# Routed chunks' copies and low parts, and attended heads' copies, given to other engines

## The diff under test

In the routed stage VectorE makes the low parts of chunks 0, 2, 4, 6, 8, 9 (before: 3, 5, 8, 9) and GpSimd those of 1, 3, 5, 7. The square of chunk 8 goes from ScalarE to GpSimd. VectorE copies `cwT` from PSUM in place of ScalarE. ScalarE makes the high parts of chunks 0 and 1 ahead of the copies of layer two's values, and these copies are spread over the loop of the routed chunks. In layer two's attention ScalarE copies the attended heads of items 0 to 5, ahead of its exponential of the same slot; VectorE keeps those of items 6 and 7. In layer one VectorE copies all, as before.

```diff
--- before.py
+++ after.py
@@ -48,8 +48,8 @@
 CF = CR + CS
 ROUTED_SCALE = 2.5
 RING0S = 4
-F0_LOW_ON_DVE = (3, 5, CF - 2, CF - 1)
-SQ_ON_POOL = (1, 3, 5, CF - 1)
+F0_LOW_ON_DVE = (0, 2, 4, 6, CF - 2, CF - 1)
+SQ_ON_POOL = (1, 3, 5, CF - 2, CF - 1)
 KEYS_IN_ROUTER = {1: 8, 3: 13, 5: 15}
 LAG0 = 3
 
@@ -85,6 +85,11 @@
 
     pair, half, bp = j // 4, j % 4 // 2, j % 2
     return pair, half, bp, PAIR * pair + bp
+
+
+def attended_on_act(L, j):
+
+    return L == 1 and j < ITEMS - 2
 
 
 def second_half(b):
@@ -1093,6 +1098,10 @@
                 if 2 <= k < ITEMS + 2 and (L, k) != (0, 2):
                     weights_T(L, k - 2)
                 before_exp(k)
+                if 2 <= k < ITEMS + 2 and attended_on_act(L, k - 2):
+                    act.wait_ge(X[L]["pv_psum"], k - 1)
+                    half, bp = of_item(k - 2)[1:3]
+                    S_.copy(oT[:, half * HALF:(half + 1) * HALF, bp], by_batch(bank(6, P, BANK), HALF)).then_inc(X[L]["oT_sb"], 1)
                 if (L, k) == (0, 1):
                     for n in range(2):
                         values(0, n, values_bank(0, n))
@@ -1177,20 +1186,17 @@
                         keys_ahead(i + 1)
                     if i not in SQ_ON_POOL:
                         f0_square(i)
-                for n in range(3):
-                    values(1, n, values_bank(1, n))
-                act.wait_ge(F["cwT_psum"], 1)
-                S_.copy(cwT[:], bank(7, LOW + NE, TOK)).then_inc(F["cwT_sb"], 1)
                 act.wait_ge(F["sq"], squares_before(CS)[0])
+                act.wait_ge(F["sq_pool"], squares_before(CS)[1])
                 f0_hi(0)
+                f0_hi(1)
+                values(1, 0, values_bank(1, 0))
                 f0_relu(CF - 1)
-                act.wait_ge(F["sq_pool"], squares_before(CS)[1])
-                f0_hi(1)
                 for i in range(CS, CF):
                     act.wait_ge(F["weighted"], i - CS + 1)
                     f0_hi(i)
-                    if i == CS:
-                        values(1, 3, values_bank(1, 3))
+                    if i - CS < 3:
+                        values(1, i - CS + 1, values_bank(1, i - CS + 1))
                 act.wait_ge(F["down"], CF)
                 for pr in range(NPAIR):
                     ts = slice(pr * PW, (pr + 1) * PW)
@@ -1449,7 +1455,7 @@
                         maxima(L, k)
                     below_maxima(L, k)
                 fill(k, True)
-                if 2 <= k < ITEMS + 2:
+                if 2 <= k < ITEMS + 2 and not attended_on_act(L, k - 2):
                     attended(L, k - 2)
                 for b in WO_SLOTS.get(k, ()):
                     updated(L, b)
@@ -1599,12 +1605,15 @@
 
                 next_keys()
                 router(next_keys)
+                low(0)
+                dve.wait_ge(F["cwT_psum"], 1)
+                V.tensor_copy(cwT[:], bank(7, LOW + NE, TOK)).then_inc(F["cwT_sb"], 1)
                 for i in range(CS, CF):
                     dve.wait_ge(F["bc_psum"], i - CS + 1)
                     dve.wait_ge(F["sq"], squares_before(i + 1)[0])
                     dve.wait_ge(F["sq_pool"], squares_before(i + 1)[1])
                     V.tensor_tensor(hidden0(i), hidden0(i), bank(2 + i % 2, P, TOK), ALU.mult).then_inc(F["weighted"], 1)
-                    if f0_low_on_dve(i - 1):
+                    if i > CS and f0_low_on_dve(i - 1):
                         low(i - 1)
                 if f0_low_on_dve(CF - 1):
                     low(CF - 1)
@@ -1880,12 +1889,12 @@
                     pool.wait_ge(F["router"], KEYS_IN_ROUTER[i])
                 G.tensor_tensor(hidden0(i), hidden0(i), hidden0(i), ALU.mult).then_inc(F["sq_pool"], 1)
 
-            for i in SQ_ON_POOL[:-1]:
+            for i in SQ_ON_POOL[:-2]:
                 f0_square(i)
             pool.wait_ge(F["cw"], 1)
-            f0_low(0)
+            f0_square(CF - 2)
+            f0_low(1)
             f0_square(CF - 1)
-            f0_low(1)
             for i in range(CS, CF):
                 if not f0_low_on_dve(i):
                     f0_low(i)
```

## The computation

```python
x = x + _L0_xattn_ref(_layernorm(x), ctx_768, ...)     # 32 x 128 x 128, context 32 x 77 x 96
x = x + _L0_ffn_ref(_layernorm(x), ...)                # routed
x = x + _L1_xattn_ref(_layernorm(x), ctx_768, ...)
x = x + _L1_ffn_ref(_layernorm(x), ...)                # 8 experts, hidden 512

def _xattn_ref(x, context, Wq, Wk, Wv, Wo, bo):         # 16 heads of 64
    q = split_heads(x @ Wq); k = split_heads(context @ Wk); v = split_heads(context @ Wv)
    sim = einsum('bhid,bhjd->bhij', q, k) * 64 ** -0.5
    attn = softmax(sim)
    out = einsum('bhij,bhjd->bhid', attn, v)
    return merge_heads(out) @ Wo + bo

def _L0_ffn_ref(...):
    topk_idx, topk_w = _router(x2, gate_w, bias_e)      # 4 of 16 experts, in 2 of 4 groups
    combine = zeros(T, 16).at[rows, topk_idx].add(topk_w)
    for wu, wd, cw in experts:                          # hidden 64 each
        acc += cw[:, None] * (relu2(x2 @ wu.T) @ wd.T)  # relu2(t) = relu(t) ** 2
    return acc + relu2(x2 @ shared_up.T) @ shared_down.T   # hidden 256
```

## Where the time went without the edit

| | |
|---|---|
| time, median of 3 | 224.78 us (224.62 to 226.16) |
| the profiled execution: time, span of the slowest core | 223.96 us, 222.1 us |
| spans of the 8 cores | 219.6 to 222.1 us |
| busy: PE, DVE, ACT, POOL | 199.6, 164.7, 129.1, 84.1 us (90%, 74%, 58%, 38%) |
| chain that ended last | PE 62%, DVE 17%, ACT 7%, issue 5%, DMA 4%, POOL 3% |

### Its profile

How to read it: one execution, slowest core, us unless ns; L and a number is a source line. 1 busy time by engine, 2 the same in 40 slices (tenths; PEclk the granted TensorE clock), 3 DMA queues, 4 the chain that set the end, 5 groups by cost and what they waited for, 6 DMA issues and landing times.

```text
span 222.1 us, 3909 instructions; the slowest of 8 cores (219.6 to 222.1 us)
## 1 busy us (share of the span) xinstructions
PE 199.6 (90%) x1385; PEld 165.6 (75%) x1385; DVE 164.7 (74%) x338; ACT 129.1 (58%) x249; POOL 84.1 (38%) x102
## 2 busy tenths in 40 slices
PE   4769999999999999678988889969898999999994
PEld 1559966789888887455566779758797989868884
DVE  0166989777875898419567996865869998999882
ACT  2126775665652689926345754444187689967750
POOL 0030724244231023356147666665111707944110
PEclk9758999999999999979999999988999999999999
DMA  5997650000060000000035212303300000000001
GB/s 96 231 232 161 182 167 0 4 0 4 0 189 3 0 3 0 0 0 1 0 71 156 94 33 64 94 4 94 96 3 0 0 0 3 0 3 0 1 0 47
DMA packets 15289, 11.33 MB, mean 51 GB/s; under 512 B 3541, under 2 KB 13327, under 8 KB 15271
## 3 DMA queue, kind: packets, MB, share of 16 engines
q1 hardware_dynamic: 15271, 11.10, 19.1%
HBM read 10.83 MB, written 0.26 MB: 50 GB/s over the span
## 4 chain that ended last, share of the span: by engine, by line
PE 62%; DVE 17%; ACT 7%; issue 5%; DMA 4%; POOL 3%; SPq 1%; DVEq 0%; ACTq 0%; POOLq 0%
PE banks L74 12%; PE banks L76 11%; PE banks L75 11%; PE banks L543 6%; PE banks L513 5%; PE banks L495 5%; DMA x<-in_x 4%; PE banks L437 3%; DVE x_mx L1411 2%; DVE f_hl L1714 2%; DVE x_prob L1418 2%; POOL f_hl L1875 2%; DVE x_rs L1424 1%; PE banks L605 1%; DVE bn L1383 1%
## 5 line engine op out<-in xcount | busy, mean ns | idle before, releaser
L1846 POOL TENSOR_TENSOR x_prob<-x_prob,x_ri 128x308 f32<-128x308 f32 x32 | 21.9, 705 | 33.9 <-DVE x_ri L1426 33.9
L1714 DVE TENSOR_TENSOR f_hl<-f_h,f_hh 128x512 fp32r<-128x512 f32 x32 | 31.2, 985 | 2.4 <-ACT f_hh L1287 1.8
L1280 ACT ACTIVATE f_h<-banks,f_cols 128x256 f32<-128x256 f32 (+1 forms) x48 | 24.5, 546 | 10.0 <-PE banks L76 9.7
L1839 POOL TENSOR_TENSOR f_w_l<-raw,f_w_h 128x512 fp32r<-128x512 f32 x16 | 21.1, 1324 | 11.9 <-ACT f_w_h L1056 11.9
L74 PE MATMUL banks<-f_hh,f_w_h 128*128 128x256 f32 (+1 forms) x58 | 20.6, 355 | 4.2 <-POOL f_hl L1875 1.7
L1090 ACT COPY x_pT<-banks 77x512 f32<-77x512 f32 x32 | 17.1, 583 | 7.5 <-PE banks L495 7.4
L74 PE MATMUL banks<-xh,f_w_h 128*128 128x256 f32 (+1 forms) x58 | 19.8, 342 | 0.3 <-issue 0.3
L495 PE MATMUL banks<-ident,x_prob 128*77 128x128 f32 x128 | 18.5, 286 | 1.4 <-POOL x_prob L1846 1.1
L75 PE MATMUL banks<-f_hl,f_w_h 128*128 128x256 f32 (+1 forms) x58 | 19.5, 337 | 0.0
L76 PE MATMUL banks<-f_hh,f_w_l 128*128 128x256 f32 (+1 forms) x58 | 19.4, 335 | 0.0
L75 PE MATMUL banks<-xl,f_w_h 128*128 128x256 f32 (+1 forms) x58 | 19.3, 333 | 0.0
(11 more groups left out here) (241 smaller groups left out, 514.6 us busy)
## 6 DMA issues: line engine op xcount, KB each, us to landing
raw<-in_L_ffn_W SPq DMA_DIRECT2D x8, 512.0 KB, 3.8
wo<-in_L_xattn_Wo SPq DMA_DIRECT2D x2, 512.0 KB, 8.1
raw<-in_L_xattn_Wk SPq DMA_DIRECT2D x2, 384.0 KB, 6.7
raw<-in_L_xattn_Wv SPq DMA_DIRECT2D x2, 384.0 KB, 7.5
raw<-in_L_xattn_Wq SPq DMA_DIRECT2D x2, 256.0 KB, 8.0
f_h<-in_L_ffn_up_w SPq DMA_DIRECT2D x1, 512.0 KB, 7.9
f_h<-in_L_ffn_down_w SPq DMA_DIRECT2D x1, 512.0 KB, 5.7
raw<-in_L_xattn_Wq SPq DMA_DIRECT2D x1, 512.0 KB, 7.4
```

Of the source, the lines that this page charges most:

```text
L1280: last = S_.activation(h1[:, s % RING1, hs], bank(s % 2, P, hs.stop - hs.start, hs.start), ACT.Relu, bias=cols[:, c:c + 1])
L1714: V.tensor_tensor(hl1[:, b], h1[:, b], hh1[:, b].bitcast(F32), ALU.subtract).then_inc(M["h_lo"], 1)
L1839: G.tensor_tensor(lo[0:rows, ws], raw[0:rows, s, piece * BANK:(piece + 1) * BANK], hi[0:rows, ws].bitcast(F32), ALU.subtract).then_inc(RAW ...
L1846: G.tensor_tensor(prob[:, j % 3, hs], prob[:, j % 3, hs], ri[:, j % 2, hs].unsqueeze(2).broadcast_to([P, HALF, NK]), ALU.mult).then_inc(X[ ...
```

## Forecast, written ahead of the run

The prediction took serial hand-offs through ScalarE and GpSimd to bound the routed stage, and VectorE early, then TensorE, layer two. Its sum was 224.8 - 4.1 - 0.6 = 220.1 us; it stated 220.2 us, range 218.2 to 222.7.

## On the chip

Change in run time: -2.6%.

| | before | after |
|---|---|---|
| time, median (runs) | 225.25 us (4) | 219.46 us (4), 218.17 to 220.32 |
| ratio, 95% interval | | 0.9735 (0.9672 to 0.9799) |
| profiled execution, spans of the 8 cores | 219.6 to 222.1 us | 214.5 to 217.4 us |
| busy DVE, ACT, POOL | 164.7, 129.1, 84.1 us | 163.8, 131.1, 83.3 us |

The kernel is faster by 2.65%, about 6 us. The busy times hardly moved; the waits between the engines did.

What follows compares the result with a forecast made beforehand.

Steps and rivals of the forecast that it cites:

- the forecast's path through VectorE: Routed stage: VectorE's eight products and five low parts, 9.4 us from about 91.9 us, then a 0.7 us last down projection.
- the rival that feared GpSimd's 1.28 us for them: Routed stage gains nothing as VectorE's low parts slow to 1.28 us; with late exponentials 228 us; slower by over 1%: 0.04.
- The term for this stage: Routed stage, first layer: last product read out at 103.5 in place of about 107.6 us, 4.1 us saved, all on the path.
- 1.5 us allowed for hand-offs and slower low parts: Routed stage: allowance on top of an end at 102.0 us, for hand-offs and VectorE's low parts slowed beside GpSimd's, giving 103.5.
- one of its two places: Layer two's attention, early on: one attended copy of 0.60 us stands in the chain through VectorE; net for the layer 0.6 us.
- 0.1 to 0.3 us taken back in places: Layer two: ScalarE's copy stands ahead of the exponential, ends about when subtracted scores are ready, costing 0.1 to 0.3 us.
- The other place: Layer two's attention: another attended copy delays the eighth item's sums; part of the net 0.6 us saved.
- The rival, a slower kernel by late exponentials: Layer two: exponentials 0.6 us late over six items; with no routed-stage gain 228 us; slower by over 1%: 0.04.

## Looking back

### Why the prediction was right, and where one step missed

The forecast was 220.2 us, faster; measured were 219.46 us, ratio 0.9735 (0.9672 to 0.9799). The forecast took 4.1 us off the routed stage and 0.6 us off layer two; the stages gave 5.07 and 0.61 us. (Its sum gives 220.1; the stated 220.2 is 0.1 us above it.)

**Main cause: the hand-offs of the routed stage.** From the end of the router to the finished down projection the stage took 18.41 us before and 13.34 us after (medians of 8 cores). With this part of the change alone the kernel took 220.47 us, a ratio of 0.9778. Before, ScalarE copied three values (1.44 us) and the transposed weights ahead of the first high part, and GpSimd then made a low part, a square and a low part in a row (1.28 + 1.00 + 1.23 us). Until then TensorE could not start the second down projection, and VectorE sat idle 5.22 us. That start moved from 6.57 us behind the router's end (core 3) to 3.26 us (core 6 after). The hand-offs are worth 3.8 of the stage's 5.07 us; the rest is TensorE's clock, which their gaps had let fall (below).

**The two halves share it.** With the low parts and squares divided as before and all else changed, the stage took 15.3 us on seven cores. With only ScalarE's three values put first again it took 15.1 us. Each half taken back costs 2.0 and 1.8 us, together about the 3.8 us that the hand-offs are worth at the upper clock (below). VectorE's copy of the transposed weights stayed in both runs; what it gives by itself no run shows. The forecast spoke of two values' copies moved behind high parts; the change moves all three that had stood ahead of the first one.

**VectorE and TensorE share the new stage's pace.** The forecast let the new stage end when VectorE was through 9.4 us of products and low parts, plus a last down projection. On core 6 that work ran from 92.65 to 102.35 us, 9.7 us, with waits of 0.50 and 0.20 us for TensorE inside, and TensorE's last down projection started at 102.50 us, 0.15 us behind it. The chain that ended last spends 8.7 us of the stage's 13.33 us on TensorE and 1.4 us on VectorE. So both were nearly full; the forecast's path through VectorE is near the truth, though not the only one. VectorE's low parts took 0.69 to 0.90 us each, so the rival that feared GpSimd's 1.28 us for them didn't come.

**The term for this stage was under-sized: 4.1 us forecast, 5.07 us measured at the median.** The sum was read from core 3, whose stage had been one of the two short ones, 17.84 us, and let the new stage end 13.7 us behind the router (103.5 - 89.78). It ended after 13.3 us, so 0.4 us of the 1.5 us allowed for hand-offs and slower low parts were too much. The other 0.6 us is that on six cores the stage had been 18.39 to 18.51 us. This difference between the cores is TensorE's clock, which the forecast had no term for. Behind the gaps TensorE ran at 1.2 GHz (granted 0.50) on core 0 from 94 to 98 us, on core 3 only from about 97 us. With dummy matmuls in the gaps and every hand-off as before, the granted clock stayed at 1.00 and the stage took 17.17 us on all cores; the kernel took 224.18 us, a ratio of 0.9942 (0.9912 to 0.9971). So of the 5.07 us about 1.2 us are the clock and 3.8 us the hand-offs (17.17 to 13.34). The forecast 4.1 us was not hand-offs alone either: read from core 3, it held the 0.7 us that the lower level cost there (17.84 to 17.17), unnamed. The Trainium skill (TensorE: Matmul & The Clock Gate, section What's actually happening) says that a gate sets the clock by how busy TensorE has been recently; the run with filled gaps agrees, as the dummy matmuls were all it added and the granted clock stayed at 1.00.

**Layer two: 0.6 us forecast, 0.61 us measured, but one of its two places gave nothing, and that the net agrees is luck.** Layer two's attention works through 8 items of heads, one in each slot; the forecast counted VectorE's copy of an item's attended heads, 0.60 us, that stood in the chain in slot 3, another one ahead of the eighth item's sums, and 0.1 to 0.3 us taken back in places. Taking the first away moved nothing there: from the first maxima to the fourth item's sums it took 13.69 us before and after. VectorE's next operation, the rounding copy of the next stage's query and key weights, had filled the place: 0.60 us of the attended copy and 0.74 us of the rounding copy in the chain before became 1.34 us of the rounding copy alone. It ran beside GpSimd's low part of the weights and ended 0.14 to 0.15 us after it in both, while a rounding copy of the same shape took 0.29 us when GpSimd did nothing. With this operation and its three small followers moved two slots on, the same stretch took 12.54 us and the kernel 218.03 us, a ratio to the kernel before of 0.9693; so VectorE did set the pace there. The Trainium skill (GPSIMD Engine Reference, section Specifications) states that GpSimd shares its SBUF interfaces with VectorE, with contention with VectorE's instructions in a mode with two ports or with two inputs in SBUF. The three rows of this rounding copy, 0.81, 1.41 and 1.17 us against the 0.29 us without GpSimd, agree with such a wait; that it is this interface and not another resource no run here separates.

The other place held. The copy of the sixth item's heads had stood ahead of the eighth item's sums, and from the fourth to the eighth item's sums it took 17.34 us in place of 17.95 us. With VectorE's copies put back it was 17.95 us again. VectorE before, core 3:

```profile
145.06 0.68 DVE L1431 COPY x_oT<-banks 128x512 f32<-128x512 f32 x1
145.67 0.78 DVE L1424 TENSOR_REDUCE x_rs<-x_prob 128x8 f32<-128x616 f32 x1
```

**ScalarE's place for the copies cost nothing at the end of the items.** The forecast feared 0.1 to 0.3 us of delayed exponentials. Some came: in slot 5 the subtracted scores were ready at 129.37 us and the exponential started at 129.71 us. The sums behind it waited longer for TensorE and the update of x (131.40 us), so it was hidden. The rival, a slower kernel by late exponentials, didn't come. ScalarE and VectorE after, core 6:

```profile
129.22 0.58 ACT L1104 COPY x_oT<-banks 128x512 f32<-128x512 f32 x1 [0.68 <-PE banks L518]
129.71 0.72 ACT L1089 ACTIVATE x_prob<-x_prob 128x616 f32<-128x616 f32 x1
...
131.20 0.29 DVE L1442 TENSOR_TENSOR x<-x,banks 128x128 f32<-128x128 f32 x1 [1.83 <-PE banks L548]
131.40 0.79 DVE L1430 TENSOR_REDUCE x_rs<-x_prob 128x8 f32<-128x616 f32 x1
```

**The stage behind was unchanged,** as forecast: from the second feed-forward's first softmax maxima to the end 69.94 us before and 69.90 us after. Between the eighth item's sums and these maxima single cores show 4.9 to 7.3 us: 4.9 to 5.0 us where the granted clock was 1.00 over the stretch (core 2 before), 6.3 to 6.6 us at 0.73 to 0.74 (core 3 before), 7.2 to 7.3 us at 0.53 (core 7 before). Which cores get which differs from run to run, and this scatter blurs the totals by more than 0.5 us while the stage times hold to 0.1 us or less on most cores.

### What to carry to other kernels

Where an engine has work between two others, count its operations in a row up to the point at which the next engine may start, and not its busy share: GpSimd was busy 38% of the span and set the pace here with three operations. Before an operation on the chain is counted as saved, look at what runs on the other engine at the new time of its successor; an operation that ends with its neighbour's, as the rounding copy did here, doesn't end sooner by starting earlier. Compare stages inside every core before sizing a term from one core, as the clock's level can differ between them.

### What the runs showed of the hardware

- Before the change the granted clock fell from 1.00 to 0.50 behind short gaps: on core 0 behind waits of TensorE of 0.39 and 1.29 us, on core 3 some 3 us later, behind waits of 0.42, 1.30 and 1.28 us. Nine dummy matmuls in the gaps kept it at 1.00 and saved 0.7 to 1.3 us of the stage. With low parts and squares divided as before, TensorE waited 1.60 to 1.63 us on every core; on seven the stage took 15.3 us, on the eighth, where the granted clock was 0.60 over 94 to 98 us, 16.7 us. So the length of one wait didn't decide it.
- A rounding copy of 256 columns from SBUF to SBUF on VectorE took 0.81, 1.41 and 1.17 us beside a GpSimd operation of 1.27 to 1.28 us, and ended 0.14 to 0.15 us behind it each time; one of the same shape took 0.29 us with GpSimd idle.
- After the change GpSimd's square took 1.50 us at 90.43 us beside VectorE's first low part, whose two inputs both lie in SBUF, and 1.03 us at 93.15 us beside a product of VectorE that reads one input from PSUM.
